# Gate rows of odd routed steps in a buffer of their own, and the first shared weights split earlier

### What does this kernel compute?

```python
mod = (_silu(L0_c) @ L0_wmod).reshape(L0_c.shape[0], 6, 1, -1)
sa, ca, ga, sb, cb, gb = (mod[:, j] for j in range(6))   # ga, gb: kept at least 0.25 from zero
h = _layernorm(x) * (1 + ca) + sa
x = x + ga * attention(h)              # causal, 16 heads of 16
h = _layernorm(x) * (1 + cb) + sb
# feed-forward
comb = two best sigmoid scores of each token, made to sum to 1
gate = _silu(einsum('th,eih->tei', h, wg));  up = einsum('th,eih->tei', h, wu)
out = einsum('te,teh->th', comb, einsum('tei,ehi->teh', gate * up, wd))
out = out + einsum('tji,jhi->th', _silu(h @ sg) * (h @ su), sd)   # two shared experts
x = x + gb * out
```

### What does the change do?

Gate rows of odd steps go to a buffer `gate_odd` with a semaphore of its own, and GpSimd gathers for step k + 2 after the addition of step k, where it gathered for step k + 1. The memory for it comes from `r_t`, which keeps two tiles instead of five. The five tiles of the first shared expert are split behind units 9, 16, 18, 22 and 25 of attention (VectorE a unit later), in the order 4, 0, 1, 2, 3, where the memory of each is free by then; to that end `wv_raw` moves behind `wv_hi` and `wv_lo`, and `bqk_sb` behind `spare`. The first gate and up products wait for all five tiles at once.

```diff
@@ -136,7 +136,8 @@
         xt_f = sb("xt_f", [P, KC, P], where=a3)
-        r_t = sb("r_t", [P, IT, P], where=a3)
+        r_t = sb("r_t", [P, 2, P], where=a3)
+        gate_odd = sb("gate_odd", [P, C], where=a3)
@@ -146,19 +147,19 @@
         wc_lo = sb("wc_lo", [P, 2, KC, C], f32r, where=a1)
-        wv_raw = sb("wv_raw", [P, KC, C], where=a1)
         wv_lo = sb("wv_lo", [P, KC, C], f32r, where=a1)
+        wv_raw = sb("wv_raw", [P, KC, C], where=a1)
         sc_sb = sb("sc_sb", [P, KC, B], where=a1)
+        splits_to = nc.sbuf_bytes_remaining
+
+        spare = sb("spare", [P, SPARE], where=a1)
         bqk_sb = sb("bqk_sb", [P, 2, 2], where=a1)
-        splits_to = nc.sbuf_bytes_remaining
-
-        spare = sb("spare", [P, SPARE], where=a1)
@@ -306,7 +307,7 @@
         s_of = sem("s_of")
-        s_grow = sem("s_grow")
+        s_grow = [sem(f"s_grow{odd}") for odd in range(2)]
@@ -341,6 +342,8 @@
         UE = NCH * IT
+        SPLIT_AT = (9, 16, 18, 22, 25)
+        SPLIT_TILE = (4, 0, 1, 2, 3)
@@ -492,11 +495,12 @@
-        def shared_low(engine, i):
-
-            engine.wait_ge(s_wh, i + 1)
-            engine.tensor_tensor(w_lo[:, i, :], w_raw[:, SHARED_AT[0], i, :], w_hi[:, i, :].bitcast(fp32),
-                                 ALU.subtract).then_inc(s_wlo, 1)
+        def shared_low(dve, j):
+
+            i = SPLIT_TILE[j]
+            dve.wait_ge(s_wh, j + 1)
+            dve.tensor_tensor(w_lo[:, i, :], w_raw[:, SHARED_AT[0], i, :], w_hi[:, i, :].bitcast(fp32),
+                              ALU.subtract).then_inc(s_wlo, 1)
@@ -590,9 +594,9 @@
                 for t, block in enumerate(blocks):
-                    pool.indirect_dma_start(gate_rows[:, t, :], None, rows_dram.rearrange("b i c -> (b i) c"),
+                    pool.indirect_dma_start(gate_odd[:, :] if k % 2 else gate_rows[:, t, :], None, rows_dram.rearrange("b i c -> (b i) c"),
                                             bass.IndirectOffsetOnAxis(ap=of_slot[:, block, AT_GATE - C:AT_GATE - C + 1].bitcast(i32),
-                                                                      axis=0)).then_inc(s_grow, 16)
+                                                                      axis=0)).then_inc(s_grow[k % 2], 16)
@@ -610,14 +614,15 @@
             pool.wait_ge(s_of, 16)
-            gather_gates(0, blocks_at(0))
+            for k in range(2):
+                gather_gates(k, blocks_at(k))
                 add_step(k, blocks_at(k))
-                if k + 1 < STEPS:
-                    gather_gates(k + 1, blocks_at(k + 1))
+                if k + 2 < STEPS:
+                    gather_gates(k + 2, blocks_at(k + 2))
@@ -938,7 +943,9 @@
                 ch, i = u // IT % NCH, u % IT
-                if u % UE < IT:
+                if u < IT:
+                    pe.wait_ge(s_wlo, IT)
+                elif u % UE < IT:
@@ -1061,7 +1068,7 @@
                 d = w_raw[:, ds(eid, 1), i, 2 * KC * P:WC].rearrange("p a w -> p (a w)")
-                pe.matmul(ps[:, 6, 0:C], r_t[:, i, :], d, start=i == 0, stop=i == IT - 1, skip_group_check=True).then_inc(s_rdn, 1)
+                pe.matmul(ps[:, 6, 0:C], r_t[:, i % 2, :], d, start=i == 0, stop=i == IT - 1, skip_group_check=True).then_inc(s_rdn, 1)
@@ -1149,7 +1156,8 @@
-            def shared_high(i):
+            def shared_high(j):
+                i = SPLIT_TILE[j]
@@ -1197,10 +1205,9 @@
                     values_out(U // 2)
-                if U == UNITS - 7:
+                if U in SPLIT_AT:
                     act.wait_ge(s_ws[0], 16)
-                if 0 <= U - (UNITS - 7) < IT:
-                    shared_high(U - (UNITS - 7))
+                    shared_high(SPLIT_AT.index(U))
@@ -1284,7 +1291,7 @@
                 act.wait_ge(s_rtr, pair * IT + i + 1)
-                act.activation(r_t[:, i, :], ps[:, i, SW:SW + P], ACT.Copy).then_inc(s_rtc, 1)
+                act.activation(r_t[:, i % 2, :], ps[:, i, SW:SW + P], ACT.Copy).then_inc(s_rtc, 1)
@@ -1497,8 +1504,8 @@
                     modulated(TASKS[U - 2][1])
-                if 0 <= U - (UNITS - 6) < IT:
-                    shared_low(dve, U - (UNITS - 6))
+                if U - 1 in SPLIT_AT:
+                    shared_low(dve, SPLIT_AT.index(U - 1))
@@ -1709,12 +1716,12 @@
                 dve.wait_ge(s_rdn, (pair * 2 + odd + 1) * IT)
-                dve.wait_ge(s_grow, (pair * 3 + 2 + odd) * 16)
+                dve.wait_ge(s_grow[odd], (pair + 1) * (1 if odd else TB) * 16)
                     last = dve.scalar_tensor_tensor(out=y_out[:, t, :], in0=ps[:, 5 + odd, t * C:(t + 1) * C], scalar=weight,
-                                                    in1=gate_rows[:, t, :], op0=ALU.mult, op1=ALU.mult)
+                                                    in1=gate_odd[:, :] if odd else gate_rows[:, t, :], op0=ALU.mult, op1=ALU.mult)
```

More of the change, by code:

```diff
@@ L157, in adaln_block_kernel @@
         sc_sb = sb("sc_sb", [P, KC, B], where=a1)
-        bqk_sb = sb("bqk_sb", [P, 2, 2], where=a1)
         splits_to = nc.sbuf_bytes_remaining
         spare = sb("spare", [P, SPARE], where=a1)
+        bqk_sb = sb("bqk_sb", [P, 2, 2], where=a1)
         attention_from = nc.sbuf_bytes_remaining
```

### Where does the old version spend its time?

The page is one execution under the profiler, slowest core; times in us unless marked ns, Lnnn a source line. Parts: engine busy times, 40 slices in busy tenths (PEclk is TensorE's granted clock), DMA queues, the critical chain, the costliest instruction groups (busy, mean ns, idle before and its releaser), DMA issues.

```text
span 402.3 us, 7396 instructions
## 1 busy us (share of the span) xinstructions
PE 353.7 (88%) x2464; PEld 299.2 (74%) x2465; DVE 246.4 (61%) x563; ACT 205.4 (51%) x489; POOL 108.5 (27%) x124
## 2 busy tenths in 40 slices
PE   1794898999999699999989988999999999999950
PEld 1662676686866588888778888798989898989940
DVE  1586496879698956246882367556556564747420
ACT  2541476857779542283322446555556464546410
POOL 3151343000000100000045606144343434343433
PEclk9996599999999999999989999999999999999995
DMA  8599994828920079978044235543333333333252
GB/s 287 170 314 315 245 400 141 266 91 275 307 65 2 0 295 386 353 279 361 0 130 174 106 45 82 90 66 57 62 63 62 56 66 57 71 54 72 42 145 26
DMA packets 33207, 61.14 MB, mean 152 GB/s; under 512 B 6444, under 2 KB 27180, under 8 KB 31760
## 3 DMA queue, kind: packets, MB, share of 16 engines
q1 hardware_dynamic: 24464, 47.42, 34.2%
q0 software_dynamic: 6832, 11.33, 15.2%
q10 hardware_dynamic: 1888, 2.10, 1.8%
HBM read 41.87 MB, written 20.02 MB: 154 GB/s over the span
## 4 chain that ended last, share of the span: by engine, by line
PE 48%; DVE 21%; issue 8%; DMA 7%; ACT 7%; POOL 5%; DVEq 2%; ACTq 1%; POOLq 0%; SPq 0%
PE ps L675 29%; PE ps L844 4%; POOL slots_x L583 4%; DVE nmax L1386 3%; PE ps L1064 3%; PE ps L826 2%; PE ps L1038 2%; DVE r_lo L1722 2%; PE ps L831 2%; PE ps L860 2%; DMA wmod_first<-in_wmod 2%; DVE p_t L1393 2%; DMA slots_x<-x_all,slot_i 2%; DMA st_k<-k_dram 1%; ACT w_hi L1260 1%
## 5 line engine op out<-in xcount | busy, mean ns | idle before, releaser
L601 POOL DMA_INDIRECT acc<-y_out,of_slot x23 | 36.7, 1596 | 83.5 <-DVE y_out L1716 81.0
L675 PE MATMUL ps<-xt_hi,w_hi 128*128 128x256 f32 x160 | 49.3, 308 | 0.0
L1138 ACT ACTIVATE p_sb<-ps,nmax 128x256 f32<-128x256 f32 (+1 forms) x128 | 43.5, 439 | 7.2 <-DVE nmax L1386 7.2
L675 PE MATMUL ps<-xt_hi,w_lo 128*128 128x256 f32 x160 | 45.2, 282 | 0.0
L675 PE MATMUL ps<-xt_lo,w_hi 128*128 128x256 f32 x160 | 45.1, 282 | 0.0
L1684 DVE TENSOR_TENSOR r_f<-r_f,ps 128x256 f32<-128x256 f32 x40 | 16.8, 421 | 45.4 <-ACT r_f L1273 45.4
L1674 DVE TENSOR_TENSOR w_lo<-w_raw,w_hi 128x768 fp32r<-128x768 f32 x37 | 35.4, 958 | 8.5 <-ACT w_hi L1260 7.1
L1386 DVE TENSOR_REDUCE nmax<-ps 128x2 f32<-128x256 f32 x64 | 32.5, 549 | 11.8 <-PE ps L831 11.6
L1038 PE MATMUL ps<-w_raw,xt_f 128*128 x140 | 36.0, 379 | 0.0
L675 PE MATMUL ps<-h_hi,w_hi 128*128 128x512 f32 x80 | 32.6, 408 | 0.0
L1273 ACT ACTIVATE r_f<-ps 128x256 f32<-128x256 f32 x40 | 15.4, 384 | 33.6 <-PE ps L675 22.7
(11 more groups left out here) (251 smaller groups left out, 949.8 us busy)
## 6 DMA issues: line engine op xcount, KB each, us to landing
w_raw<-in_experts SPq DMA_DIRECT2D x8, 1920.0 KB, 12.4
st_q<-q_dram SPq DMA_DIRECT2D x8, 512.0 KB, 5.5
w_raw<-in_shared SPq DMA_DIRECT2D x2, 1920.0 KB, 11.3
st_k<-k_dram SPq DMA_DIRECT2D x6, 512.0 KB, 6.7
slots_x<-zeros SPq DMA_DIRECT2D x8, 260.0 KB, 8.3
q_dram<-c_hiq SPq DMA_DIRECT2D x8, 256.0 KB, 2.4
q_dram<-c_loq SPq DMA_DIRECT2D x8, 256.0 KB, 2.7
k_dram<-c_lok SPq DMA_DIRECT2D x8, 256.0 KB, 3.9
```

The costliest lines, as they stand in the source:

```text
L601: pool.indirect_dma_start(acc[:, :], bass.IndirectOffsetOnAxis(ap=of_slot[:, block, AT_TOKEN - C:AT_TOKEN - C + 1].bitcast(i32), axis=0), ...
L675: last = pe.matmul(dst, a, m, start=start and j == 0, stop=stop and j == len(pairs) - 1, skip_group_check=skip)
L1138: last = act.activation(p_sb[:, U % SR, o:o + (qt + 1) * P], ps[:, 2 * (U % 2) + i, QK[qt]:QK[qt] + (qt + 1) * P], ACT.Exp, bias=nmax[:, U ...
```

### How long did it take before?

| what | value |
|---|---|
| median of 3 runs | 403.39 us (403.19 to 403.44) |
| the profiled execution's own time | 404.07 us |
| its span in the profile | 402.3 us |
| TensorE busy | 353.7 us (88%) |
| VectorE busy | 246.4 us (61%) |
| ScalarE busy | 205.4 us (51%) |
| GpSimd busy | 108.5 us (27%) |
| chain that ended last, by engine | TensorE 48%, VectorE 21%, DMA 7%, ScalarE 7%, GpSimd 5% |

### What was expected?

The prediction took late gate rows to hold up the end and VectorE to bound late attention. It summed 403.4 - 3.3 - 2.0 + 0.3 = 398.4 us, range 396.6 to 400.8.

### What happened to the run time?

Run time went down by 1.1%.

The changed kernel takes 399.04 us in the median (397.87 to 399.34, 4 runs) against 403.29 us (402.75 to 403.44, 4 runs) of the kernel before: 4.25 us less, a ratio of the means of 0.9892 with a 95% interval of 0.987 to 0.9914. The profiled executions have spans of 397.3 and 402.3 us.

What follows compares the result with a forecast made beforehand.

Steps and rivals of the forecast that it cites:

- That the last weighting waits for its gate rows, and that with the rows early the addition before it ends last: End of the kernel: the last weighting sat 5.18 us for gate rows; gathered a step earlier, the addition before ends last.
- That this gains 3.3 us, with 2.3 us for a landing: End: the addition leaves GpSimd at 386.15 us, lands in about 2.3, so the last weighting starts 3.3 us earlier.
- That the other routed steps gain nothing: Routed loop: the weighting never waited for gate rows there, so the other steps gain nothing.
- That VectorE bounds the late units and the five splits hold it up there: Attention, 124 to 138 us: VectorE, busy 13.20 of 14 us, bounds; four of five splits leave, taking 3.8 us off.
- That 2.0 us would be won late: Late attention: TensorE becomes the bound, at most 3.1 us less; the last batch's normalisation keeps about 1, so 2.0 gained.
- That 0.3 us would be lost early: Early attention, 66 to 117 us: the splits moved there cost 0.3 us, as engines have slack.
- the way to slower: Early units lack slack: each of four splits holds the chain 1.83 us; 7.3 lost, 5.3 gained, 405.4 us; chance 0.05.

### Why the prediction held, and where its terms were off

The measured 4.25 us have two causes of about equal size. The gate rows are there before the last weighting: 2.12 us in the traces, and with this part alone the kernel took 400.83 us beside 402.92 (ratio 0.9929, interval 0.9903 to 0.9955). And VectorE's splits are gone from the late units of attention, where VectorE was the bound: 2.27 us net in the traces, 1.44 of them won because TensorE's clock no longer falls. With this part alone the kernel took 401.61 us beside 402.93, which as a time alone is not clear of no change (interval 0.9937 to 1.0007); there the trace carries it.

- *That the last weighting waits for its gate rows, and that with the rows early the addition before it ends last.* Right. Before, it idled 5.18 us until the gate rows; in the changed kernel it idled 3.06 us until the addition's landing.
- *That this gains 3.3 us, with 2.3 us for a landing.* The term was mis-sized: it gained 2.12 us. The 2.3 us had been read from an addition that landed ahead of the output copy. The next to last addition left GpSimd at 383.35 us, while that copy, issued at 378.27, was still under way (it landed at 386.05), and took 3.50 us from GpSimd's end to the weighting. With an eighth of the copy it took 2.32 us and the kernel 397.87 instead of 399.04 us. A duration had been carried from one place to another where the queues were not as empty. And it is the change that left them less empty: from issue to landing the copy takes 7.5 to 7.8 us in the three profiles with the gate rows early and a whole copy, and 5.3 to 5.4 us in the four with the rows late, where it has all but landed when this addition leaves GpSimd (386.58 beside 386.15 us in the kernel before); in the one of the four whose trace holds this addition's landing it took 2.2 us. Two gathers for the next wide step now stand just ahead of the copy (at 376.40 and 377.72 us), where one for the odd step stood (379.30 us before); that these make it longer was not tested by itself.
- *That the other routed steps gain nothing.* Right: the additions of a wide step and those of the next wide one lie 19.39 us apart in the changed kernel (276.06 to 295.45 us) and 19.38 before (278.95 to 298.33). Three tiles of `r_t` fewer and the extra gather ahead of the first step (0.96 us of GpSimd, at 243.79) cost nothing that shows: the first scatter and the next to last addition are ahead by 2.88 and 2.84 us.
- *That VectorE bounds the late units and the five splits hold it up there.* Right, and shown: with ScalarE's halves of the splits moved and VectorE's left where they were the kernel took 402.93 us beside 402.92 of the kernel before, and 0.34 us was won late instead of 1.85. But of the 3.8 us that were to leave VectorE there only 2.85 did, three splits: the fifth of the kernel before began at 139.02 us, behind the stretch.
- *That 2.0 us would be won late.* 1.85 us was, up to the last norm of batch 2 (batches and units are counted from 0), but the term left out what comes behind it. VectorE's lateness had made TensorE idle for 2.16 us (0.95 in the changed kernel) and then for 0.61 us, its clock had fallen to a mean of 0.61 from 138 to 142 us, and transposes and first products ran at 1.2 GHz. Without the fall another 1.44 us is won. The kernel before, with TensorE's idle time filled by useless products, kept the full clock and took 401.66 us beside 402.93.
- *That 0.3 us would be lost early.* 1.02 us was. Four moved splits cost 0.26 us each in the mean, far from the 1.83 us of the way to slower, but three times the estimate. The first cost 0.31 us (ScalarE's half, which cost as much when moved alone), those behind units 16 and 18 nothing, and the one behind unit 22 cost 0.72 us: it stands on VectorE just ahead of the low parts of batch 1's second norm, and the maxima behind those came at 120.12 instead of 119.70 us although the unit had started 0.29 us earlier. Slack of an engine in a stretch (VectorE 21.43 of 25 us before) says little on whether one place in it is free.

The sum, 3.3 + 2.0 - 0.3 = 5.0 us, came out at 2.12 + 1.85 + 1.44 - 1.02 = 4.39 us by the traces. Two terms were too good by 1.2 and 0.7 us, and one that was not in the sum at all gave 1.44 us back. Without that one the traces come to 2.95 us and 400.3 us, close to the upper end of the range; that the forecast of 398.4 came within 0.7 us of the measured time is in part luck.

### What carries over to other kernels?

A wait that is removed at the end of a kernel is worth the distance to the next release, so that release has to be sized where it happens, with the traffic that is beside it there. Work off a saturated engine is worth more than its time when the engine it keeps waiting loses its clock: look at the granted clock behind the wait before sizing the gain. And when work is moved into slack, look at what stands right behind the place it lands in: on VectorE one split of 0.95 us cost nothing behind one unit and 0.72 us behind another.

### What did the runs show of the hardware that was not expected?

- Products in an idle stretch made the kernel faster, 401.66 us beside 402.93. The mean clock from 138 to 142 us was 0.61, 0.57, 0.60 and 0.63 in the four profiled kernels in which TensorE had waited 2.16 or 2.17 us there, and 1.00 in the four in which it had waited 0.95 us or been kept busy. The Trainium skill's "TensorE: Matmul & The Clock Gate", section "What's actually happening", says that a gate sets the engine's clock by how busy it has been recently. The traces agree: the same four transposes took 0.89 to 1.09 us in the first four and 0.63 us in the others. But the length of a wait does not settle it. In all eight profiles TensorE waited 1.77 to 1.79 us for VectorE's `act_lo` some 200 us in. Behind that wait the clock fell in five of them, the kernels before and after among them (mean 0.81 from 199 to 208 us), and stayed at 1.00 in three; windows of the kernel before and of the first profile with the gate rows alone:

```profile
199.00:208.00 9.00, 7.22 (x32) 5.81 (x30) 8.28 (x32) 1.75 (x3) 2.00 (x2) 0.81 0.13 25
...
199.00:208.00 9.00, 7.23 (x43) 6.00 (x42) 8.31 (x32) 2.35 (x4) 2.79 (x3) 1.00 0.21 49
```

  In the three the next Silus came about 1.5 us sooner, counted from the first scatter. No run shows what decides it, and it makes spans of single profiles differ without a change of the program.
- An accumulating transfer of 128 rows takes 2.3 us from GpSimd's end to its landing when little is beside it and 3.5 us beside a copy of 1 MB. The Trainium skill's "DMA: Bandwidth & Descriptors", section "SWDGE vs HWDGE vs iDMA", says that GpSimd's transfers and those of the other queues feed different queues of the same engines, which take turns; the landing of 2.32 us with an eighth of the copy fits.
- Executions also differ upstream, by 0.8 to 1.3 us, through one pair of instructions. The low parts of the last batch's first norm are made on VectorE just when GpSimd begins a product of its own. In the kernel before GpSimd was first:

```profile
55.87 2.39 POOL L560 TENSOR_TENSOR y_gated<-ga_b,bo_b 128x1024 f32<-128x1024 f32 x1 [11.99 <-DMA cb_b<-rows_dram]
...
56.53 2.27 DVE L669 TENSOR_TENSOR h_lo<-h_full,h_hi 128x512 fp32r<-128x512 f32 x1
```

  In the changed kernel VectorE was:

```profile
56.72 0.68 DVE L674 TENSOR_TENSOR h_lo<-h_full,h_hi 128x512 fp32r<-128x512 f32 x1
56.98 2.66 POOL L564 TENSOR_TENSOR y_gated<-ga_b,bo_b 128x1024 f32<-128x1024 f32 x1 [12.70 <-DMA cb_b<-rows_dram]
```

  The operation took 2.26 to 2.80 us in the three profiles in which GpSimd had started first and 0.68 or 0.69 us in the others, and which comes first hangs on when a transfer lands. The Trainium skill's "SBUF — State Buffer", section "SBUF: two separate sides", says that a VectorE operation with two SBUF inputs and a GpSimd operation that reads SBUF lock each other out for a whole instruction. These rows agree: VectorE's operation ends at 58.80 us, 0.54 us behind GpSimd's. The order of the pair is why the changed kernel was ahead by 0.59 us before its first moved split, and why single profiles are compared here from one instruction to the next and not by their spans.
